# A four-layer graph network: the gate sums of its recurrent layer made in PSUM, and the work of all five engines in another order

## The chip, the cores and the metric

One Trainium2 chip, one core of it. The metric is the device time of one execution in microseconds (us), lower is better. The program is written at the level of engines: each of TensorE (PE), VectorE (DVE), ScalarE (ACT), GpSimd (POOL) and SyncE (SP, which issues the DMAs) runs its own list of instructions strictly in order, and they meet only at semaphores.

## What is computed

64 graphs of 128 nodes with 256 features go through four layers. Each layer's output is added to its input and normalised over the features. Cut to what matters:

```python
x = layernorm(x + (adj @ x) @ W0 + b0)                        # layer 0
h = x @ W1                                                    # layer 1: graph attention
e = leaky_relu(h @ a1 + (h @ a2).T) * adj
x = layernorm(x + elu(softmax(e) @ h + beta * h))
q, k, v = split(x @ wqkv)                                     # layer 2: 8 heads, masked by adj
o = softmax(mask(q @ k.T * scale)) @ v @ wp + bp
x = layernorm(x + o + layernorm(o) * gamma + lbeta)
h = x                                                         # layer 3: gated recurrent, 3 steps
for _ in range(3):
    a = adj @ h                                               # both halves of av are the same here
    z = sigmoid(av @ W3.T + b3 + h @ U3.T + c3)
    r = sigmoid(av @ W4.T + b4 + h @ U3.T + c3)
    v = tanh(av @ W5.T + b5 + (r * h) @ U5.T + c5)
    h = (1 - z) * h + z * v
x = layernorm(x + h)
```

Both gates, z and r, add the same product h @ U3.

## The kernel before

**Tiling.** The 64 graphs are cut into 16 groups of G = 4. The two feature blocks of 128 (KB = 2) are the k_ or o in the names. A 512-column product is one feature block of four graphs. Every fp32 product is made of three matmuls of split operands (`three`, lines 256 to 260: low x high, high x low, high x high), so a product "features" is 2 x 3 = 6 matmuls of 512 columns. PSUM has four two-bank tiles: CP (layers 0 and 1), MP (layer 2), GP and GQ (layer 3).

**Order.** The layers are a software pipeline. `run` (line 262 on) walks one list per engine, TENSOR_ORDER, SCALAR_ORDER, VECTOR_ORDER, POOL_ORDER and SYNC_ORDER, written out by hand at the top of the file, once for each iteration g = -4 to 15. An entry `g_u5.4+1` means: part `u5` of layer 3 (g), number 4, for group g+1. The prefixes are c (layers 0 and 1), m (layer 2) and g (layer 3). In the iterations -1 to 12 all three kinds are there; the iterations before and behind have a part of them.

**Layer 3 by parts.** n = 0 to 5 is step and block: n // 2 is the step, n % 2 the block. `a` (adjacency product) writes GP; ACT `a_hi` and DVE `a_lo` split it. `hu` (U3) writes GQ and ACT `hu_copy` (line 581) brings it to SBUF. `r` (W4) writes GP, DVE `r_sum_part` (line 851) adds hu, ACT `r_tanh_part` (line 586) follows, then DVE `rh` (861), ACT `r_hi` (591), DVE `r_lo` (867). `z` (W3) writes GQ over hu, DVE `z_sum_part` (line 872) adds hu, ACT `z_tanh_part` (596) follows. `v5` (W5) and `u5` (U5, needs both `r_lo`) add up in GP, ACT `hv_tanh` (603) follows, DVE `h_update` (879, 882, 885) makes the new h, PE `hn_turn` (1121) transposes it in GQ.

**The seam between two iterations.** The last normalisation of layer 2 (`x3_norm`, DVE line 833, named m_norm1.0 and .1) waits for POOL's `m_rstd`; behind it PE's `x3t` (m_x3t, line 944) transposes x3. ACT then copies it twice out of MP (`ht0_part` line 563, `h0_hi_part` line 569), and only then may `x2t` (m_x2t) write MP. POOL's `xb` (c_xb, line 413) and `keep_x3` (m_keep, line 450) are copies of 128x1024 with an operand added or multiplied. SP's `load_x` (c_load) waits for both y products and for xb of the group before; `spread_k` (m_spread) issues four DMAs.

Of the kernel before, what the change touches and what calls it, by code (L numbers as in the profile page):

```python
# [51 lines left out]
    c_yhi.0+3 c_yhi.1+3 m_vcopy.1+2 m_qhi.0+2 m_qhi.1+2 g_hucopy.1+1 g_norm+0 m_exp.0+2 g_rtanh.0+1  # L52
    c_norm0.0+3 m_exp.1+2 g_rtanh.1+1 c_norm0.1+3 g_rhi.0+1 g_rhi.1+1 g_ztanh.0+1 c_x1hi.0+3 c_x1hi.1+3
    m_exp.2+2 g_vtanh.0+1 g_ztanh.1+1 g_vtanh.1+1 m_ptcopy.0+2 m_ptcopy.1+2 c_hcopy.0+3 g_hhi.0+1
    c_hcopy.1+3 g_hncopy.0+1 m_ohi.0+2 g_hhi.1+1 m_exp.3+2 g_hncopy.1+1 g_ahi.2+1 c_hcopy.2+3 c_hcopy.3+3
    m_exp.4+2 g_ahi.3+1 g_hucopy.2+1 m_ptcopy.2+2 m_exp.5+2 m_ptcopy.3+2 g_hucopy.3+1 c_exp+3 g_rtanh.2+1
    m_ohi.1+2 g_rtanh.3+1 g_rhi.2+1 g_rhi.3+1 c_etcopy+3 m_exp.6+2 m_exp.7+2 c_eluexp.0+3 g_ztanh.2+1
    g_vtanh.2+1 m_ptcopy.4+2 m_ptcopy.5+2 m_ohi.2+2 g_hhi.2+1 g_ztanh.3+1 g_vtanh.3+1 m_ptcopy.6+2
    m_ptcopy.7+2 g_hncopy.2+1 m_ohi.3+2 g_ahi.4+1 g_hhi.3+1 g_hncopy.3+1 c_eluexp.1+3 c_norm1.0+3
    g_ahi.5+1 m_norm0.0+2 g_hucopy.4+1 g_hucopy.5+1 g_rtanh.4+1 m_norm0.1+2 g_rtanh.5+1 g_rhi.4+1  # L60
# [4 lines left out]
    c_ylo.0+3 c_ylo.1+3 g_stats+0 m_qlo.0+2 m_qlo.1+2 c_x1sum.0+3 c_stats.0+3 m_max.0+2 g_rsum.0+1
    c_x1sum.1+3 c_stats.1+3 m_max.1+2 g_rsum.1+1 g_zsum.0+1 g_rh.0+1 m_max.2+2 g_rh.1+1 m_prd.0+2
    m_prd.1+2 g_rlo.0+1 g_rlo.1+1 m_max.3+2 c_x1lo.0+3 g_zsum.1+1 c_x1lo.1+3 g_update.0+1 g_update.1+1
    m_olo.0+2 g_hlo.0+1 m_prd.2+2 g_hlo.1+1 m_max.4+2 m_max.5+2 g_alo.2+1 m_prd.3+2 g_alo.3+1 c_scores+3
    g_rsum.2+1 g_rsum.3+1 m_prd.4+2 m_prd.5+2 c_erd+3 m_olo.1+2 g_rh.2+1 g_rh.3+1 m_max.6+2 g_rlo.2+1
    m_max.7+2 g_rlo.3+1 c_eluin.0+3 m_prd.6+2 g_zsum.2+1 m_prd.7+2 c_eluout.0+3 g_update.2+1 g_zsum.3+1  # L70
    m_olo.2+2 g_hlo.2+1 c_stats.2+3 g_update.3+1 m_olo.3+2 c_eluin.1+3 g_alo.4+1 m_obias.0+2 g_hlo.3+1
    m_stats.0+2 m_obias.1+2 c_eluout.1+3 g_alo.5+1 m_stats.1+2 c_stats.3+3 g_rsum.4+1 m_x3sum.0+2
    g_rsum.5+1 g_rh.4+1 m_stats.2+2 g_rh.5+1 g_rlo.4+1 m_x3sum.1+2 g_rlo.5+1 m_stats.3+2 g_zsum.4+1
# [12 lines left out]
def gnn_stack(nc, x, adj, adj_t, w0, b0, w1, a_vec, beta, wqkv, wp, bp, gamma, lbeta,  # L86
# [5 lines left out]
    with ctx:  # L92
# [163 lines left out]
        def three(pe, dst, lhs, rhs, start, stop):  # L256

            pe.matmul(dst, lhs[0], rhs[1], start=start, stop=False)  # L258
            pe.matmul(dst, lhs[1], rhs[0], start=False, stop=False)  # L259
            return pe.matmul(dst, lhs[0], rhs[0], start=False, stop=stop)  # L260
# [900 lines left out]
```

## Time and profile before

| | us |
|---|---|
| median of 3 runs | 1556.54 (1550.92 to 1556.84) |
| profiled execution | 1557.64 |
| its span, first to last instruction | 1555.7 |
| outside the span | 1.9 |

| engine | busy us | share of the span | instructions |
|---|---|---|---|
| PE matmul | 1437.7 | 92% | 8768 |
| DVE | 1287.0 | 83% | 3824 |
| ACT | 1046.7 | 67% | 2716 |
| POOL | 600.9 | 39% | 843 |

A busy PE is not PE at its peak: matmuls overlap, so what counts is the distance from one start to the next, the pitch. A wait of an engine off the bound costs nothing by itself. The 1.9 us outside the span are launch and end.

### The profile page before, as it was taken

The page shows a single profiled execution, that of the slowest core. Times are in us where ns is not written, and L with a number is a line of the kernel's source. Part 1 is how long each engine was busy: PE and PEld are TensorE (multiplying, and loading weights), DVE is VectorE, ACT ScalarE, POOL GpSimd, SP SyncE. Part 2 cuts the span into 40 slices and gives each one's busy share as a digit, 9 for nine tenths or more (in the row PEclk, how much of TensorE's full clock was granted, in tenths as well). Part 3 has the DMA queues.
Part 4 walks back from the last instruction along what each step waited for, and adds up shares of the span by engine and source line. Part 5 has one row for each costly group of instructions (what it writes and reads, how often), then busy time and mean ns, then how long its engine had stood idle before and what let it go on. Part 6 is the DMA issues. An engine that isn't in the chain of part 4 may idle for free.

```text
span 1555.7 us, 27313 instructions
## 1 busy us (share of the span) xinstructions
PE 1437.7 (92%) x8768; PEld 1198.8 (77%) x8768; DVE 1287.0 (83%) x3824; ACT 1046.7 (67%) x2716; POOL 600.9 (39%) x843
## 2 busy tenths in 40 slices
...
DMA packets 41295, 39.90 MB, mean 26 GB/s; under 512 B 3777, under 2 KB 41153, under 8 KB 41153
## 3 DMA queue, kind: packets, MB, share of 16 engines
...
q8 instruction: 71, 1.16, 0.3%
q14 instruction: 72, 0.58, 0.1%
...
## 4 chain that ended last, share of the span: by engine, by line
PE 55%; DVE 27%; ACT 9%; issue 7%; POOL 1%; DMA 0%; SPq 0%; DVEq 0%; ACTq 0%; POOLq 0%
PE MP L258 6%; PE MP L260 5%; PE MP L259 5%; PE GP L258 4%; PE GP L260 4%; PE GP L259 4%; PE GQ L258 3%; PE GQ L259 3%; PE GQ L260 3%; PE GP L950 3%; DVE x L833 3%; DVE r_lo L867 3%; PE MP L944 2%; PE GQ L1121 2%; PE CP L258 2%
## 5 line engine op out<-in xcount | busy, mean ns | idle before, releaser
L431 POOL TENSOR_TENSOR p<-p,prd 128x512 f32<-128x512 f32 x128 | 163.4, 1291 | 306.3 <-DVE prd L804 306.3
L536 ACT ACTIVATE p<-p,pnm 128x128 f32<-128x128 f32 x512 | 199.2, 395 | 21.3 <-DVE pnm L798 20.3
L258 PE MATMUL GP<-a_lo,w_hi 128*128 128x512 f32 x384 | 156.3, 407 | 0.0
L260 PE MATMUL GP<-a_hi,w_hi 128*128 128x512 f32 x384 | 152.1, 396 | 0.0
L259 PE MATMUL GP<-a_hi,w_lo 128*128 128x512 f32 x384 | 151.8, 395 | 0.0
L380 POOL TENSOR_TENSOR gln_ve<-gln_mv,eps 128x4 f32<-128x4 f32 x16 | 3.2, 202 | 301.2 <-DVE gln_mv L705 301.2
L794 DVE CUSTOM_DVE_ANT_0 p<-MP,mask 128x128 f32<-128x128 f32 x512 | 118.1, 285 | 0.2 <-issue 0.2
L536 ACT ACTIVATION_READ_ACCUMULATOR p<-p,pnm 128x1 f32 x512 | 98.4, 192 | 0.0
L596 ACT ACTIVATE zt<-zt,bias_z 128x512 f32<-128x512 f32 x96 | 68.8, 717 | 43.7 <-DVE zt L872 43.2
L851 DVE TENSOR_TENSOR rt<-GP,hu 128x512 f32<-128x512 f32 x96 | 66.3, 690 | 34.5 <-PE GP L260 32.8
L861 DVE SCALAR_TENSOR_TENSOR rt<-rt,ht 128x512 f32<-128x512 f32 x96 | 89.2, 941 | 0.4 <-ACT rt L586 0.4
L867 DVE TENSOR_TENSOR r_lo<-rt,r_hi 128x512 fp32r<-128x512 f32 x96 | 86.3, 911 | 3.7 <-ACT r_hi L591 3.4
L603 ACT ACTIVATE hv<-GP,bias_v 128x512 f32<-128x512 f32 x96 | 65.3, 680 | 30.4 <-PE GP L260 28.6
L586 ACT ACTIVATE rt<-rt,bias_r 128x512 f32<-128x512 f32 x96 | 68.5, 715 | 25.1 <-DVE rt L851 25.1
L260 PEld LDWEIGHTS GP<-a_hi,w_hi 128*128 128x128 f32 x384 | 72.1, 188 | 17.0
L259 PEld LDWEIGHTS GP<-a_hi,w_lo 128*128 128x128 f32 x384 | 72.2, 188 | 16.4
L258 PEld LDWEIGHTS GP<-a_lo,w_hi 128*128 128x128 f32 x384 | 72.2, 188 | 16.1 <-DVE a_lo L845 0.4
L845 DVE TENSOR_TENSOR a_lo<-GP,a_hi 128x512 fp32r<-128x512 f32 x96 | 64.4, 685 | 22.4 <-ACT a_hi L576 22.4
L258 PE MATMUL CP<-w_lo,c_hi 128*128 128x256 f32 (+1 forms) x256 | 77.7, 304 | 5.5 <-DVE c_lo L724 4.1
L258 PE MATMUL GQ<-h_lo,u_hi 128*128 128x512 f32 x192 | 79.8, 416 | 1.9 <-DVE hv L897 1.8
L258 PE MATMUL GP<-r_lo,u_hi 128*128 128x512 f32 x192 | 78.8, 411 | 1.6 <-DVE r_lo L867 1.4
L581 ACT ACTIVATE hu<-GQ 128x512 f32<-128x512 f32 x96 | 55.3, 591 | 36.9 <-PE GQ L260 36.9
...
## 6 DMA issues: line engine op xcount, KB each, us to landing
kd_both<-k_both SPq DMA_DIRECT2D x128, 128.0 KB, 2.6
...
```

The lines of the kernel that those rows point to most:

```text
L258: pe.matmul(dst, lhs[0], rhs[1], start=start, stop=False)
L259: pe.matmul(dst, lhs[1], rhs[0], start=False, stop=False)
L260: return pe.matmul(dst, lhs[0], rhs[0], start=False, stop=stop)
L431: pool.tensor_tensor(p, p, prd[b % 2][:, block_heads(k_)].unsqueeze(2).to_broadcast((128, HB, N)), ALU.mult).then_inc(sc_norm, 1)
L536: last = act.activation(p[:, h_, :], p[:, h_, :], ACT.Exp, bias=pnm[b % 2][:, h_:h_ + 1], scale=SCALE, accum_out=pden[b % 2][:, h_:h_ + 1])
L586: act.activation(rt[:, k_, :, :], rt[:, k_, :, :], ACT.Tanh, bias=bias_r[:, k_:k_ + 1], scale=0.5).then_inc(r_tanh, 1)
L596: act.activation(zt[:, k_, :, :], zt[:, k_, :, :], ACT.Tanh, bias=bias_z[:, k_:k_ + 1], scale=0.5).then_inc(z_tanh, 1)
L603: act.activation(hv[:, k_, :, :], feat(GP)[:, k_, :, :], ACT.Tanh, bias=bias_v[:, k_:k_ + 1]).then_inc(hv_tanh, 1)
L794: last = dve.tensor_tensor_reduce(p[:, h_, :], heads(MP)[:, h_, :], mask[:, :], 1.0, LOWEST, ALU.add, ALU.max, pmax[b % 2][:, h_:h_ + 1])
L851: dve.tensor_tensor(rt[:, k_, :, :], feat(GP)[:, k_, :, :], hu[:, k_, :, :], ALU.add).then_inc(r_sum, 1)
L861: dve.scalar_tensor_tensor(out=rt[:, k_, :, :], in0=rt[:, k_, :, :], scalar=1.0, in1=before(n)[:, k_, :, :], op0=ALU.add, op1=ALU.mult).th ...
L867: dve.tensor_tensor(rlo[:, k_, :, :], rt[:, k_, :, :], rhi[:, k_, :, :], ALU.subtract).then_inc(rh_lo, 1)
```

## The change

The gate sums move into PSUM. `hu` leaves its accumulation open in GQ, `r` (W4) adds onto it there, and `r_tanh` reads GQ. Then `z` adds a product with W34 = W3 - W4 onto the same bank, which turns the sum hu + W4 a into hu + W3 a, and `z_tanh` reads GQ. `hu_copy`, `r_sum_part` and `z_sum_part` go with their semaphores. `z` now waits for `r_tanh`; `v5` waits for `a_lo` instead of `r_sum`; `hn_turn` no longer waits for `z_sum`. One subtraction of 128x512 is added once, at the start, to make W34, and ACT's `gate_weights` waits for it. All five orders are new. `c_y.0` with its split is done four groups ahead, near the end of an iteration; `g_u5.5` stands at the head of the next one; `m_keep` moves from +1 near the head of POOL's list to +2 at its end, ahead of the next `c_xb`; `m_spread.0` moves ahead of `c_load`.

```diff
 TENSOR_ORDER = """
-    c_y.0+3 m_x3t+1 g_a.0+1 g_a.1+1 m_x2t.0+2 m_x2t.1+2 c_y.1+3 g_turn.4+0 g_turn.5+0 m_k.0+2 m_k.1+2
-    g_hu.0+1 m_v.0+2 m_v.1+2 m_q.0+2 m_q.1+2 c_out0.0+3 g_hu.1+1 g_r.0+1 m_score.0+2 c_out0.1+3
...
-    m_turn.4+2 m_turn.5+2 g_z.3+1 m_mix.2+2 g_u5.3+1 g_turn.2+1 m_turn.6+2 m_turn.7+2 c_hp.1+3 m_mix.3+2
-    g_a.4+1 m_proj.0+2 g_turn.3+1 m_proj.1+2 g_a.5+1 g_hu.4+1 g_hu.5+1 g_r.4+1 g_r.5+1 g_v.4+1 g_z.4+1
-    g_z.5+1 g_v.5+1 g_u5.4+1 g_u5.5+1
+    g_u5.5+0 m_x3t+1 c_y.1+3 g_a.0+1 g_a.1+1 m_x2t.0+2 m_x2t.1+2 g_turn.4+0 g_turn.5+0 c_out0.0+3 m_k.0+2
+    m_k.1+2 g_hu.0+1 c_out0.1+3 m_v.0+2 m_v.1+2 g_hu.1+1 m_q.0+2 m_q.1+2 g_r.0+1 c_x1t.0+3 g_r.1+1 c_x1t.1+3
+    m_score.0+2 m_score.1+2 g_v.0+1 g_z.0+1 m_score.2+2 m_score.3+2 g_v.1+1 c_h.0+3 c_h.1+3 g_u5.0+1
+    m_turn.0+2 m_turn.1+2 g_u5.1+1 m_mix.0+2 g_z.1+1 g_turn.0+1 c_h.2+3 m_score.4+2 c_h.3+3 m_score.5+2
+    g_a.2+1 m_turn.2+2 g_turn.1+1 c_s2+3 g_hu.2+1 g_a.3+1 m_turn.3+2 g_hu.3+1 m_mix.1+2 g_r.2+1 g_r.3+1
+    m_score.6+2 m_score.7+2 g_z.2+1 m_turn.4+2 g_v.2+1 m_turn.5+2 g_v.3+1 c_et+3 g_u5.2+1 m_mix.2+2 c_hp.0+3
+    g_u5.3+1 g_z.3+1 m_turn.6+2 m_turn.7+2 g_turn.2+1 c_hp.1+3 m_mix.3+2 g_turn.3+1 g_a.4+1 g_a.5+1
+    m_proj.0+2 m_proj.1+2 g_hu.4+1 g_hu.5+1 c_y.0+4 g_r.4+1 g_r.5+1 g_v.5+1 g_v.4+1 g_z.4+1 g_z.5+1 g_u5.4+1
 """
 SCALAR_ORDER = """
...
+    c_eluexp.0+3 g_hhi.3+1 g_hncopy.3+1 m_ohi.3+2 c_eluexp.1+3 g_ahi.4+1 g_ahi.5+1 m_norm0.0+2 g_rtanh.4+1
+    g_rtanh.5+1 m_norm0.1+2 c_yhi.0+4 g_rhi.4+1 c_norm1.0+3 g_rhi.5+1 g_ztanh.4+1 g_ztanh.5+1 g_vtanh.4+1
+    c_norm1.1+3 g_vtanh.5+1 m_h0hi+2 m_ht+2 c_yhi.1+4 m_x2hi.0+3 m_x2hi.1+3
 """
 VECTOR_ORDER = """
...
+    g_update.3+1 g_hlo.2+1 c_eluin.1+3 g_hlo.3+1 m_olo.3+2 c_eluout.0+3 g_alo.4+1 m_obias.0+2 m_stats.0+2
+    m_obias.1+2 g_alo.5+1 m_stats.1+2 c_stats.2+3 c_eluout.1+3 c_stats.3+3 m_x3sum.0+2 g_rh.4+1 g_rh.5+1
+    m_stats.2+2 g_rlo.4+1 m_x3sum.1+2 g_rlo.5+1 m_stats.3+2 m_norm1.0+2 m_norm1.1+2 c_ylo.0+4 g_update.4+1
+    g_update.5+1 c_ylo.1+4 m_x2lo.0+3 m_x2lo.1+3 m_h0lo+2 g_res+1 m_klo.0+3 m_klo.1+3 g_alo.0+2 g_alo.1+2
+    g_stats+1 c_x1sum.0+4 c_stats.0+4 c_x1sum.1+4 c_stats.1+4 m_qlo.0+3 m_qlo.1+3
 """
 POOL_ORDER = """
-    c_xb+3 g_rstd+0 m_x2b+2 m_keep+1 c_rstd.0+3 c_rstd.1+3 m_pnorm.0+2 m_pnorm.1+2 m_pnorm.2+2 m_pnorm.3+2
...
+    c_xb+3 c_rstd.0+3 c_rstd.1+3 g_rstd+0 m_x2b+2 m_pnorm.0+2 m_pnorm.1+2 m_pnorm.2+2 m_pnorm.3+2
+    m_pnorm.4+2 m_pnorm.5+2 c_enorm+3 m_pnorm.6+2 m_pnorm.7+2 m_residual.0+2 m_rstd.0+2 m_residual.1+2
+    m_rstd.1+2 m_gamma.0+2 c_rstd.2+3 m_gamma.1+2 m_rstd.2+2 c_rstd.3+3 m_rstd.3+2 m_keep+2
 """
-SYNC_ORDER = "c_load+4 m_spread.0+2 g_store+0 m_spread.1+2"
+SYNC_ORDER = "m_spread.0+2 c_load+4 g_store+0 m_spread.1+2"
...
-            def hu_copy(g, n):
...
             def r_tanh_part(g, n):
                 k_ = n % KB
-                act.wait_ge(r_sum, step(g, n) + 1)
-                act.activation(rt[:, k_, :, :], rt[:, k_, :, :], ACT.Tanh, bias=bias_r[:, k_:k_ + 1], scale=0.5).then_inc(r_tanh, 1)
+                act.wait_ge(r_mm, step(g, n) + 1)
+                act.activation(rt[:, k_, :, :], feat(GQ)[:, k_, :, :], ACT.Tanh, bias=bias_r[:, k_:k_ + 1], scale=0.5).then_inc(r_tanh, 1)
...
-            def r_sum_part(g, n):
...
-            def z_sum_part(g, n):
...
-                features(GQ, o, U3, hhi, hlo).then_inc(hu_mm, 1)
+                features(GQ, o, U3, hhi, hlo, stop=False).then_inc(hu_mm, 1)
 
             def r(g, n):
...
-                features(GP, o, W4, ahi, alo).then_inc(r_mm, 1)
+                features(GQ, o, W4, ahi, alo, start=False).then_inc(r_mm, 1)
 
             def z(g, n):
                 o = n % KB
-                pe.wait_ge(hu_copied, step(g, n) + 1)
-                pe.wait_ge(a_lo, step(g, n - o) + KB)
-                features(GQ, o, W3, ahi, alo).then_inc(z_mm, 1)
+                pe.wait_ge(r_tanh, step(g, n) + 1)
+                features(GQ, o, W34, ahi, alo, start=False, shared=True).then_inc(z_mm, 1)
 
             def v5(g, n):
-                pe.wait_ge(r_sum, step(g, n) + 1)
+                pe.wait_ge(a_lo, step(g, n - n % KB) + KB)
                 features(GP, n % KB, W5, ahi, alo, stop=False)
```

## Rows read from the trace of the kernel before

**Rows 1.** Stretches: length; busy PE, PEld, DVE, ACT, POOL; granted clock; DMA share; GB/s.
```profile
672.30:762.40 90.10, 87.76 (x550) 73.38 (x549) 79.72 (x238) 64.70 (x170) 37.66 (x52) 1.00 0.10 25
...
1483.50:1555.70 72.20, 53.61 (x230) 41.88 (x228) 37.19 (x68) 29.99 (x50) 4.87 (x9) 0.85 0.05 15
```
**Rows 2.** PE in order of time: start, us, line, tiles, count, idle before and releaser.
```profile
673.41 1.05 PE L950 MATMUL CP<-adjt_s,xin 128*128 128x128 f32 x8
675.69 1.09 PE L944 MATMUL MP<-ident,x 128*128 128x128 f32 x8 [1.23 <-DVE x L833]
676.62 1.95 PE L950 MATMUL GP<-adjt_s,x 128*128 128x128 f32 x16
678.91 1.06 PE L944 MATMUL MP<-ident,x 128*128 128x128 f32 x8 [0.33 <-ACT h_hi L569]
679.81 1.06 PE L950 MATMUL CP<-adjt_s,xin 128*128 128x128 f32 x8
680.70 1.04 PE L1121 MATMUL GQ<-ident,ht 128*128 128x128 f32 x8
```
**Rows 3.** The same view near the iteration's end and at the next head.
```profile
740.38 0.66 PE L1121 MATMUL GQ<-ident,ht 128*128 128x128 f32 x4
741.40 1.06 PE L1049 MATMUL MP<-ident,p 128*128 128x128 f32 x8 [0.37 <-DVE k_both L809]
...
743.85 1.16 PE L950 MATMUL GP<-adjt_s,hn 128*128 128x128 f32 x8
745.29 0.38 PE L258 MATMUL MP<-wp_lo,k_both 128*128 128x256 f32 x1 [0.28 <-DVE k_both L809]
...
752.35 0.39 PE L258 MATMUL GP<-a_lo,w_hi 128*128 128x512 f32 x1
...
755.15 0.39 PE L258 MATMUL GP<-a_lo,w_hi 128*128 128x512 f32 x1
...
763.55 1.05 PE L950 MATMUL CP<-adjt_s,xin 128*128 128x128 f32 x8
```
**Rows 4.** Groups by line and shape in 672.3 to 762.4: busy us, mean ns, idle before.
```profile
L851 DVE TENSOR_TENSOR rt<-GP,hu 128x512 f32<-128x512 f32 x6 | 4.2, 692 | 1.4 <-PE GP L260 1.3
L872 DVE TENSOR_TENSOR zt<-GQ,hu 128x512 f32<-128x512 f32 x6 | 4.0, 674 | 0.0
L581 ACT ACTIVATE hu<-GQ 128x512 f32<-128x512 f32 x6 | 3.5, 592 | 2.0 <-PE GQ L260 2.0
L586 ACT ACTIVATE rt<-rt,bias_r 128x512 f32<-128x512 f32 x6 | 4.3, 714 | 1.3 <-DVE rt L851 1.3
```
**Rows 5.** DVE in order of time at the seam of two full iterations.
```profile
760.23 0.74 DVE L702 BATCH_NORM_STATS2 mln_bn<-on 128x6 f32<-128x256 f32 x2
...
761.17 1.26 DVE L872 TENSOR_TENSOR zt<-GQ,hu 128x512 f32<-128x512 f32 x2
762.34 3.43 DVE L833 TENSOR_SCALAR x<-on,mln_rs,mln_mr 128x256 f32<-128x256 f32 x4
```
**Rows 6.** POOL in order of time at the same seam.
```profile
761.40 0.20 POOL L380 TENSOR_TENSOR mln_ve<-mln_mv,eps 128x2 f32<-128x2 f32 x1 [0.87 <-DVE mln_mv L705]
...
762.47 0.33 POOL L386 TENSOR_TENSOR mln_mr<-mln_nm,mln_rs 128x2 f32<-128x2 f32 x1
762.75 2.54 POOL L413 TENSOR_TENSOR x<-xin,b_s 128x1024 f32<-128x1024 f32 x1
```
**Rows 7.** DVE line 833 in iteration 13's head, with no c_xb, and in the prologue.
```profile
1393.44 1.37 DVE L833 TENSOR_SCALAR x<-on,mln_rs,mln_mr 128x256 f32<-128x256 f32 x4
...
127.54 4.75 DVE L833 TENSOR_SCALAR x<-on,mln_rs,mln_mr 128x256 f32<-128x256 f32 x2 [1.01 <-POOL mln_mr L386]
```
**Rows 8.** The last group's recurrence: chain that ended last, start, us, what.
```profile
1494.55 0.70 ACT hv L603
...
1501.05 0.79 PE GQ L258
```
**Rows 9.** Two-SBUF-input DVE work while POOL's p_norm runs (704.86 to 707.35).
```profile
705.09 2.81 DVE L867 TENSOR_TENSOR r_lo<-rt,r_hi 128x512 fp32r<-128x512 f32 x2 [0.24 <-ACT r_hi L591]
```

More of the change, by code:

```diff
@@ L50 @@
+    m_proj.0+2 m_proj.1+2 g_hu.4+1 g_hu.5+1 c_y.0+4 g_r.4+1 g_r.5+1 g_v.5+1 g_v.4+1 g_z.4+1 g_z.5+1 g_u5.4+1
 """
 SCALAR_ORDER = """
[L52 to L60, printed above, removed]
@@ L61 @@
-    c_norm1.1+3 g_rhi.5+1 g_ztanh.4+1 g_vtanh.4+1 g_vtanh.5+1 g_ztanh.5+1 m_ht+2 m_h0hi+2 m_x2hi.0+3
-    m_x2hi.1+3 g_ahi.0+2 m_khi.0+3 m_khi.1+3 g_ahi.1+2 g_hucopy.0+2 m_vcopy.0+3
+    m_khi.0+2 g_ahi.0+1 g_ahi.1+1 m_khi.1+2 m_vcopy.0+2 m_vcopy.1+2 c_norm0.0+3 c_norm0.1+3 m_qhi.0+2
+    m_qhi.1+2 c_x1hi.0+3 g_norm+0 g_rtanh.0+1 c_x1hi.1+3 g_rtanh.1+1 g_rhi.0+1 m_exp.0+2 g_rhi.1+1 m_exp.1+2
+    m_exp.2+2 g_vtanh.0+1 m_ptcopy.0+2 m_ptcopy.1+2 g_ztanh.0+1 c_hcopy.0+3 g_vtanh.1+1 c_hcopy.1+3
+    m_ohi.0+2 g_ztanh.1+1 g_hhi.0+1 c_hcopy.2+3 g_hncopy.0+1 g_hhi.1+1 m_exp.3+2 c_hcopy.3+3 g_hncopy.1+1
@@ L63 @@
+    c_norm1.1+3 g_vtanh.5+1 m_h0hi+2 m_ht+2 c_yhi.1+4 m_x2hi.0+3 m_x2hi.1+3
 """
 VECTOR_ORDER = """
[L65 to L73, printed above, removed]
@@ L74 @@
-    g_zsum.5+1 m_norm1.0+2 m_norm1.1+2 g_update.4+1 g_update.5+1 m_x2lo.0+3 m_x2lo.1+3 m_h0lo+2 g_res+1
-    m_klo.0+3 m_klo.1+3 g_alo.0+2 g_alo.1+2
+    g_rh.0+1 c_x1lo.0+3 m_max.0+2 m_max.1+2 g_rh.1+1 c_x1lo.1+3 g_rlo.0+1 g_rlo.1+1 m_prd.0+2 m_max.2+2
+    m_prd.1+2 m_max.3+2 m_prd.2+2 g_update.0+1 m_olo.0+2 g_update.1+1 m_max.4+2 g_hlo.0+1 g_hlo.1+1
+    m_prd.3+2 m_max.5+2 c_scores+3 g_alo.2+1 g_alo.3+1 m_olo.1+2 m_prd.4+2 g_rh.2+1 m_prd.5+2 m_max.6+2
+    g_rh.3+1 c_erd+3 m_max.7+2 g_rlo.2+1 g_rlo.3+1 m_prd.6+2 m_prd.7+2 g_update.2+1 m_olo.2+2 c_eluin.0+3
@@ L103, in gnn_stack @@
         W0, WQ, WK, WV, WP = (pair(n, [128, KB, D]) for n in ("w0", "wq", "wk", "wv", "wp"))
-        W3, W4, W5, U3, U5 = (pair(n, [128, KB, D]) for n in ("w3", "w4", "w5", "u3", "u5"))
+        W34, W4, W5, U3, U5 = (pair(n, [128, KB, D]) for n in ("w34", "w4", "w5", "u3", "u5"))
         W1 = pair("w1", [128, KB, D + 2])
```

56 lines of the change are left out of this document (22 added, 34 removed).

## The prediction

> **What bounds the kernel now.** I read the busy time by stretch first. A full iteration takes 90.1 us; in it PE is busy 87.8, DVE 79.7, ACT 64.7, POOL 37.7, and the granted clock is 1.00 [rows 1]. The 14 iterations -1 to 12 look alike, so the kernel is 14 x 90.1 us plus two ends. Then PE in order of time, by starts: two products `r.4` and `r.5`, 12 matmuls, take 2.80 us, so a product is 1.40 [rows 3], and nearly all of the iteration runs at such a pitch. c_y.0 begins at 673.41 and again at 763.55, 90.14 later [rows 2, 3]. PE is the bound, and what is to be had is where its starts lie further apart than its work:
>
> - c_y.0 is .89 of work (as c_y.1, 679.81 to 680.70), so it ends at 674.30; x3t starts at 675.69: 1.39 lost, released by DVE line 833 [rows 2].
> - a.0 and a.1 from 676.62 are 1.78; x2t starts at 678.91: 0.51 lost, released by ACT's copy of h0 [rows 2].
> - turn.2 from 740.38 is .36, m_turn.6 starts at 741.40: 0.66. a.4 from 743.85 is .89, proj.0 starts at 745.29: 0.55 [rows 3].
> - Five smaller ones, in front of u5.0, m_mix.1, m_mix.2, g_turn.2 and m_mix.3, add about 0.7 (an estimate from the same view).
>
> Together 3.8 us of 90.1. So 86.3 is the floor of an iteration as long as PE's instructions stay the same, and they do: the new list has the same 87 entries, and also the same 15 places where a product follows a transpose or a small matmul (counted in both lists). The change can take at most 3.8 x 14 = 53 us out of the middle.
>
> **What is removed.** Per iteration DVE loses 6 r_sum and 6 z_sum, 4.2 + 4.0 = 8.2 us busy; ACT loses 6 hu_copy, 3.5 us [rows 4]. r_tanh and z_tanh read PSUM instead of SBUF; line 586 takes 714 ns from SBUF, the copy of line 581 from PSUM 592 [rows 4]; between these bounds I take no gain. None of the 11.7 us is on the path by itself, as neither engine is the bound. It counts where a chain through DVE or ACT ends in one of the gaps above.
>
> **The seam, where most is lost.** Before, DVE is without a pause from the first r_sum to norm1: stats.3 begins at 760.23 and two z_sum follow, then norm1 begins at 762.34 and takes 3.43 for its four operations [rows 5]. POOL's last m_rstd is 761.40 to 762.80, and c_xb starts at 762.75 and takes 2.54 beside norm1 [rows 6]. In iteration 13, where no c_xb is left, the same four take 1.37 [rows 7]; so 2.06 of the 3.43 is c_xb. In the prologue norm1.1 alone takes 4.75 [rows 7].
>
> In the new order m_keep is ahead of c_xb and waits for norm1 (m_done) and for g_res. So POOL cannot be copying while norm1 runs, and norm1 is 1.4. Now the chain, counted from the end of `r.5` on PE. ACT: r_tanh.5 until 0.9, m_norm0.1 1.9 (two of .6, less overlap), c_yhi.0 2.4, g_rhi.4 3.0, c_norm1.0 4.0, g_rhi.5 4.6. DVE: g_rlo.5 5.4 (with a semaphore), m_stats.3 6.3 (0.94: 760.23 to 761.17) [rows 5], m_norm1.0 7.0 beside POOL's m_rstd.3, which ends at 7.9 (1.55 after the statistics), m_norm1.1 8.6. PE meanwhile has v.5, v.4, z.4, z.5, u5.4 and u5.5, six products of 1.40: 8.4. Waits left at x3t: 0.3, against 1.39. The two new positions on PE cost this place nothing: c_y.0's 0.89 of cover is replaced by the order itself, and its input load (SP's c_load, issued once c_xb has run) lands some 60 us before it is wanted.
>
> Behind x3t PE now has c_y.1 as well as a.0 and a.1, 2.7 us; ACT's two copies of MP need 2.2 (x3t ends at 676.62, x2t starts at 678.91) [rows 2]. The 0.51 goes. Next late is c_out0.0, which needs c_ylo.1 behind both updates on DVE: about 5.4 us after norm1.1 against 5.3 of PE work; I put 0.2.
>
> **The rest of the iteration.** Of the gaps there, the new list puts z.3, m_turn.6 and m_turn.7 ahead of g_turn.2, and g_turn.3, a.4 and a.5 (2.1 us) between m_mix.3 and proj.0, where a.4 (.89) stood alone. I followed every wait of the new lists in the same way, with durations of the same views. Places that stay tight: r.2, as g_alo.2/.3 are now behind c_scores on DVE (0 to 0.8, I take 0.4); c_hp.0 and m_mix.3, behind ACT's queue (0 to 0.4, 0.2); g_turn.3, behind z_tanh.3 and the update (0 to 0.6, 0.3); proj.0, behind hlo.3 and olo.3 (0 to 0.6, 0.3). With 0.3 and 0.2 from the seam that is 1.7 left. The new wait of z for r_tanh has at least one other product between in each step, so PE finds it done; behind it on PE would queue everything.
>
> Gain per iteration 3.8 - 1.7 = 2.1; 14 of them 29. Bounds: nothing left, 53; everything that is not c_xb's stays and r.2's wait is added, 3.8 - 3.0 = 0.8 each, 11.
>
> **The ends.** Prologue: norm1.1 goes from 4.75 to about .7, -4.1, with PE idle behind it; W34's subtraction is one DVE operation of 128x512, 0.7 with its wait, ahead of group 0's softmax reciprocal: +0.7; the other moves there between -3 and +3, taken as 0. Together -3. Iteration 13: the seam is free there already, so -1. Epilogue: the last group runs alone, at a mean clock of 0.85 [rows 1]; from one step's first v_tanh to the next step's hu are 6.5 us (1494.55 to 1501.05) [rows 8]. The new list ends u5.0 one product earlier in step 0 and z is out of the way in step 1: 1.4 each, -3; bounds 0 and -6.
>
> Sum against the profiled execution: 1557.6 - 29 - 3 - 1 - 3 = 1521.6. The profile is 1.1 above the median of the runs, so as a median **1521**.
>
> **The rivals.**
>
> 1. *Floor (0.14).* The small waits vanish too: PE has no gaps of note. 53 + 7 + a little from the ends = 61: 1496. For it: DVE's load falls from 79.7 to 71.5 of 90. Against: in-order queues with several near ties.
>
> 2. *The port bites at the tail (0.14).* While POOL's p_norm runs, two r_lo take 2.81 instead of 1.3 [rows 9]. In the new tail rh.4, rh.5, rlo.4, x3sum.1 and rlo.5 lie beside gamma.1, m_rstd.2 and c_rstd.3. If two of them lose 0.75 each as there [rows 9], x3t waits 1.4 longer than I think, and 14 x 1.1 of the gain goes (the rest is in slack): 1536. The Trainium skill, page "SBUF — State Buffer", section "SBUF: two separate sides", has this as a rule: GpSimd and a Vector operation with two SBUF inputs or in a two-port mode share one pair under an exclusive lock, and the loser waits for the whole instruction. By that rule such an operation could lose all of its neighbour's time, not a part of it, which points to this rival rather than to my sum.
>
> 3. *No change (0.07).* The waits only move: another chain of ACT or DVE closes at 89.6 to 90.1, for example ACT's queue, now with the tanh of PSUM directly behind each product. 1548 to 1557. Against: three of the five large gaps have a named cause that is gone.
>
> 4. *Slower (0.07): m_keep in front of c_xb.* POOL's head is blocked until g_res, some 9 us after norm1; keep (1.9) and xb (2.54) follow, and DVE's c_x1sum.0 waits for xb. Queued behind it on DVE are c_stats.0, c_x1sum.1, c_stats.1 and both m_qlo, and PE's score.0 waits for these. By my count xb is done 0.6 us ahead of c_x1sum.0's turn. It decides from there: each us beyond is a us of PE per iteration, and from 0.6 + 2.1 + 0.5 = 3.2 us of delay the kernel is over 0.5% slower than before. At 4 us it would be 1557 + 14 x 1.3 - 7, about 1568.
>
> That the change does something other than it says has no chance of note: the removed instructions are plain in it.
>
> **Numbers.** Forecast 0.58, the rivals 0.14, 0.14, 0.07, 0.07. The range that leaves out 2 in 10 goes from 1500 (nearly the floor) to 1542 (beyond rival 2). A measurement of this kernel tells about 0.5%, 8 us, from no change: faster means below 1549. Faster 0.58 + 0.14 + 0.14 = 0.86, within 0.07 + 0.01 = 0.08, slower 0.06.
>
> **What would show it.** In the trace after: an iteration of 88.0 us; line 833's four operations at 1.4 us in every iteration and POOL's x_kept ahead of c_xb; x3t within 0.3 of the last u5 matmul; x2t without a wait; the clock still 1.00. DVE at 71 to 72 us and ACT at 61 per iteration. I am wrong if DVE line 730 idles for POOL (rival 4), if lines 861 and 867 keep a mean above 900 ns in the tail (rival 2), or if PE's largest waits stand at r.2, g_turn.3 or proj.0 with over 1 us each.

## The result and the profile after

The changed kernel takes 1489.3 us (median of 4 runs, 1487.3 to 1489.8) against 1556.4 of the kernel before on the same chip: a ratio of 0.958, interval 0.957 to 0.960. That is 67 us less; the forecast was 36 less, and 1489 lies below its range. The direction held, and so did the mechanism at the seam; the size was too small. (1556.4 is the median of four runs; the three of the table above give 1556.5.)

The profiled execution has a span of 1487.9 us against 1555.7. I split the 67.8 at two marks on PE, the first x3t of the pipeline and the x3t 14 iterations later, at the head of iteration 13:

| part | before | after | difference | forecast |
|---|---|---|---|---|
| start to the first x3t | 132.4 | 116.3 | -16.0 | -3 |
| 14 iterations | 1262.5 (90.2 each) | 1217.0 (86.9 each) | -45.5 | -29 |
| iteration 13 and the epilogue | 160.8 | 154.6 | -6.2 | -4 |

The stretch of one iteration after, with the columns of [rows 1]:

```profile
640.10:726.90 86.80, 86.61 (x551) 73.13 (x550) 67.97 (x226) 60.80 (x164) 34.23 (x52) 1.00 0.10 26
```

PE has the same 550 matmuls and is busy nearly all of the time. DVE fell by 11.7 us and ACT by 3.9. POOL fell by 3.4 although it lost no instruction: its eight `p_norm` alone are busy 8.3 us instead of 10.3. The seam on PE, by starts, against [rows 2]:

```profile
724.33 0.40 PE L256 MATMUL GP<-r_hi,u_hi 128*128 128x512 f32 x1
724.91 1.09 PE L926 MATMUL MP<-ident,x 128*128 128x128 f32 x8 [0.19 <-DVE x L826]
725.84 1.06 PE L932 MATMUL CP<-adjt_s,xin 128*128 128x128 f32 x8
726.74 1.95 PE L932 MATMUL GP<-adjt_s,x 128*128 128x128 f32 x16
728.52 1.04 PE L926 MATMUL MP<-ident,x 128*128 128x128 f32 x8
```

A u5 matmul has a pitch of 0.23, so x3t comes 0.35 later than it could (1.39 before), and x2t waits for nothing. On DVE and POOL at the same seam, against [rows 5, 6]:

```profile
722.20 0.76 DVE L826 TENSOR_SCALAR x<-on,mln_rs,mln_mr 128x256 f32<-128x256 f32 x2
724.12 0.73 DVE L826 TENSOR_SCALAR x<-on,mln_rs,mln_mr 128x256 f32<-128x256 f32 x2 [1.17 <-POOL mln_mr L382]
```
```profile
723.89 0.20 POOL L382 TENSOR_TENSOR mln_mr<-mln_nm,mln_rs 128x2 f32<-128x2 f32 x1
733.97 1.90 POOL L446 TENSOR_TENSOR x_kept<-x,one 128x1024 f32<-128x1024 f32 x1 [9.88 <-DVE hv L879]
735.82 2.41 POOL L409 TENSOR_TENSOR x<-xin,b_s 128x1024 f32<-128x1024 f32 x1
```

POOL blocks on `x_kept` for 9.88 us, and `c_xb` follows only then. The four normalisations take 0.76 + 0.73 = 1.5 instead of 3.43. Some groups by line and shape of the stretch (busy us, mean ns, idle before), of the same view as [rows 4]:

```profile
L854 DVE TENSOR_TENSOR r_lo<-rt,r_hi 128x512 fp32r<-128x512 f32 x6 | 4.3, 726 | 1.2 <-ACT r_hi L582 1.1
L848 DVE SCALAR_TENSOR_TENSOR rt<-rt,ht 128x512 f32<-128x512 f32 x6 | 4.0, 686 | 4.5 <-ACT rt L577 4.5
L826 DVE TENSOR_SCALAR x<-on,mln_rs,mln_mr 128x256 f32<-128x256 f32 x4 | 1.5, 415 | 1.2 <-POOL mln_mr L382 1.2
...
L577 ACT ACTIVATE rt<-GQ,bias_r 128x512 f32<-128x512 f32 x6 | 4.1, 682 | 3.2 <-PE GQ L256 3.2
```

The two groups of the reset gate's path in one full iteration of the kernel before, for comparison (lines 861 and 867 are there what 848 and 854 are after):

```profile
L861 DVE SCALAR_TENSOR_TENSOR rt<-rt,ht 128x512 f32<-128x512 f32 x6 | 5.7, 962 | 0.0
L867 DVE TENSOR_TENSOR r_lo<-rt,r_hi 128x512 fp32r<-128x512 f32 x6 | 5.5, 936 | 0.2 <-ACT r_hi L591 0.2
```

`rh` went from 962 to 686 ns in the mean and `r_lo` from 936 to 726. These are DVE operations with two SBUF inputs, and the means hide that only five of the twelve were slow: `r_lo.0`, `r_lo.1` [rows 9], `rh.2` and `rh.3` lay beside POOL's `p_norm` and took 1.2 to 1.5 us each, `rh.5` beside `m_gamma` took 0.99; the other seven took 0.68. Before, the two `rh` of step 1 on DVE and what runs on POOL:

```profile
727.92 2.66 DVE L861 SCALAR_TENSOR_TENSOR rt<-rt,ht 128x512 f32<-128x512 f32 x2
```
```profile
728.54 2.93 POOL L431 TENSOR_TENSOR p<-p,prd 128x512 f32<-128x512 f32 x2
```

After, none of the twelve is beside `p_norm`; `r_lo.4`, beside `m_gamma`, takes 0.89. Part of the load moved on: the first operation of the first update is now the one beside `p_norm`, 1.27 instead of 0.68.

```profile
672.35 1.27 DVE L861 TENSOR_TENSOR hv<-hv,ht 128x512 f32<-128x512 f32 x1 [0.40 <-ACT hv L594]
```

What is left, 2.3 us of DVE's work per iteration, is relief which the sum did not have. The tanh out of PSUM costs 682 ns against 714 out of SBUF, no gain to speak of, as taken.

### The profile page after: what moved, and what is told of

It is laid out like the page before. It is cut to its first block, busy times and chain, and to the rows that moved or that the text cites. A ratio compares the mean times of both kernels' runs of the same rounds, so it can differ in the third digit from the quotient of the medians.

```text
span 1487.9 us, 26738 instructions
## 1 busy us (share of the span) xinstructions
PE 1408.5 (95%) x8768; PEld 1183.8 (80%) x8768; DVE 1103.0 (74%) x3633; ACT 984.1 (66%) x2620; POOL 552.6 (37%) x843
## 4 chain that ended last, share of the span: by engine, by line
PE 68%; POOL 11%; DVE 10%; issue 6%; ACT 3%; DMA 0%; SPq 0%; POOLq 0%; ACTq 0%; DVEq 0%
PE GQ L254 7%; PE GQ L256 6%; PE GQ L255 6%; PE MP L254 5%; PE MP L256 5%; PE MP L255 5%; PE GP L254 4%; PE GP L255 4%; PE GP L256 4%; PE GP L932 4%; PE MP L1031 3%; PE CP L254 2%; PE MP L926 2%; POOL on L439 2%; PE CP L256 2%
## 5 line engine op out<-in xcount | busy, mean ns | idle before, releaser
L254 PE MATMUL GQ<-a_lo,w_hi 128*128 128x512 f32 x384 | 157.4, 410 | 0.0
L256 PE MATMUL GQ<-a_hi,w_hi 128*128 128x512 f32 x384 | 151.9, 395 | 0.0
L255 PE MATMUL GQ<-a_hi,w_lo 128*128 128x512 f32 x384 | 151.5, 395 | 0.0
L787 DVE CUSTOM_DVE_ANT_0 p<-MP,mask 128x128 f32<-128x128 f32 x512 | 118.0, 285 | 1.1 <-issue 1.1
L434 POOL TENSOR_TENSOR x2b<-ob,x2b 128x512 f32<-128x512 f32 x32 | 41.4, 1293 | 168.9 <-DVE ob L809 168.9
L577 ACT ACTIVATE rt<-GQ,bias_r 128x512 f32<-128x512 f32 x96 | 65.3, 682 | 53.1 <-PE GQ L256 53.1
L861 DVE TENSOR_TENSOR hv<-hv,ht 128x512 f32<-128x512 f32 x96 | 74.7, 779 | 32.0 <-ACT hv L594 32.0
L254 PEld LDWEIGHTS GQ<-a_lo,w_hi 128*128 128x128 f32 x384 | 72.2, 188 | 21.6 <-DVE a_lo L838 3.4
L256 PEld LDWEIGHTS GQ<-a_hi,w_hi 128*128 128x128 f32 x384 | 72.1, 188 | 17.6
L255 PEld LDWEIGHTS GQ<-a_hi,w_lo 128*128 128x128 f32 x384 | 72.2, 188 | 15.0
L587 ACT ACTIVATE zt<-GQ,bias_z 128x512 f32<-128x512 f32 x96 | 65.8, 685 | 27.8 <-PE GQ L256 27.5
```

The source lines that it names most:

```text
L254: pe.matmul(dst, lhs[0], rhs[1], start=start, stop=False, skip_group_check=shared)
L255: pe.matmul(dst, lhs[1], rhs[0], start=False, stop=False, skip_group_check=shared)
L577: act.activation(rt[:, k_, :, :], feat(GQ)[:, k_, :, :], ACT.Tanh, bias=bias_r[:, k_:k_ + 1], scale=0.5).then_inc(r_tanh, 1)
L587: act.activation(zt[:, k_, :, :], feat(GQ)[:, k_, :, :], ACT.Tanh, bias=bias_z[:, k_:k_ + 1], scale=0.5).then_inc(z_tanh, 1)
L787: last = dve.tensor_tensor_reduce(p[:, h_, :], heads(MP)[:, h_, :], mask[:, :], 1.0, LOWEST, ALU.add, ALU.max, pmax[b % 2][:, h_:h_ + 1])
L861: dve.tensor_tensor(v_, v_, h_, ALU.subtract).then_inc(hv_diff, 1)
```

## The experiments

All kernels were timed against the kernel before on their own chip, where it took 1552.9 (the first four below), 1551.5 (`c_y.0` late, layer 0 late, and the two added loads) and 1552.6 (the rest). A gain in us is counted from these, and from 1556.4 only for the changed kernel itself; the ratios are the safer comparison. Periods are read from one trace each. "Period" is the distance of two x3t on PE in the middle of the run: 90.1 before, 86.8 after. "First x3t" is the length of the prologue: 132.4 before, 116.3 after.

### One part alone in the old lists

**The sums in PSUM and nothing else**: after's parts of layer 3 and W34, with before's five lists less the entries of the removed copies and sums.

```
 SCALAR_ORDER  -g_hucopy.0..5
 VECTOR_ORDER  -g_rsum.0..5  -g_zsum.0..5
```

> The gate sums in PSUM alone: the five lists of the kernel before, with only the removed entries taken out. Theory A (the removed DVE and ACT work itself closes the gaps): at the seam DVE has 2.4 us less ahead of norm1, so the 1.39 us at x3t goes, and most of the 1.5 us around g_turn.2, m_turn.6 and proj.0; c_xb still lies beside norm1 (3.4 us for the four). 14 x 2.5 = 35 us less than before: about 1521. Theory B (the new lists bring the gain, the sums only allow them): only the 1.39 at x3t goes, 14 x 1.4 = 20 us less: about 1536, and the prologue up to the first x3t stays at 132 us. Theory C (the lists alone): no more than 5 us less.

Measured: 1562.1, ratio 1.005 (1.003 to 1.007), period 90.5, first x3t 131.7. The removal of 8.2 us of DVE and 3.5 us of ACT work per iteration makes this kernel 9 us slower. Theories A and B both let x3t's wait go, and it stayed; of the three only C, which gave the removal alone next to nothing, is not contradicted. The seam on PE is as it was:

```profile
674.77 1.05 PE L929 MATMUL CP<-adjt_s,xin 128*128 128x128 f32 x8
677.04 1.09 PE L923 MATMUL MP<-ident,x 128*128 128x128 f32 x8 [1.22 <-DVE x L823]
```

and the groups of DVE in a full iteration of this kernel show why:

```profile
L851 DVE TENSOR_TENSOR r_lo<-rt,r_hi 128x512 fp32r<-128x512 f32 x6 | 5.6, 950 | 0.2 <-ACT r_hi L579 0.2
...
L823 DVE TENSOR_SCALAR x<-on,mln_rs,mln_mr 128x256 f32<-128x256 f32 x4 | 3.5, 915 | 1.0 <-POOL mln_mr L379 1.0
```

DVE now idles 1.0 us for POOL's `m_rstd` and then still needs 3.5 for norm1. What ends the seam is not how much DVE has to do but when POOL's statistics come and what POOL does beside norm1.

**`m_keep` alone**, in the kernel before:

```diff
 POOL_ORDER
-    c_xb+3 g_rstd+0 m_x2b+2 m_keep+1 ...
+    c_xb+3 g_rstd+0 m_x2b+2 ... m_rstd.3+2 m_keep+2
```

> The kernel before with one entry moved: m_keep from +1 near the head of POOL's list to +2 at its end, ahead of the next c_xb. If c_xb beside norm1 is what made norm1 3.43 us: the four take 1.4 us in every iteration, x3t's 1.39 us wait is gone, and the prologue's 4.75 us becomes 0.7: 14 x 1.4 + 4 = 23 us less, about 1533. If norm1's length had nothing to do with c_xb: no change, 1556. If the wait behind m_keep hurts (c_x1sum late): slower than before, and DVE waits for POOL's line 413.

Measured: 1532.4, ratio 0.986 (0.983 to 0.989), period 88.7, first x3t 125.9, as expected. One entry moved on one engine gives about 20 us. On DVE and PE:

```profile
746.79 1.37 DVE L833 TENSOR_SCALAR x<-on,mln_rs,mln_mr 128x256 f32<-128x256 f32 x4
```
```profile
747.99 1.05 PE L950 MATMUL CP<-adjt_s,xin 128*128 128x128 f32 x8
748.88 1.04 PE L944 MATMUL MP<-ident,x 128*128 128x128 f32 x8
752.04 1.06 PE L944 MATMUL MP<-ident,x 128*128 128x128 f32 x8 [0.33 <-ACT h_hi L569]
```

Norm1 is 1.37 as in iteration 13 [rows 7], x3t directly follows c_y.0 (0.89), and x2t's wait is left: 1.4 off the period, the first of the gaps.

**Both together:**

> Both together, the lists otherwise those of the kernel before. Theory A: both act on the same wait at x3t, so it adds only the prologue's 4 us to the sums alone: about 1517. If the two were independent: the sum of both gains, some 50 us less, 1506. What then remains to the changed kernel's 1489 is what the new lists bring: by my theory some 25 us, of which 11 us in the prologue.

Measured: 1538.7, ratio 0.990 (0.987 to 0.993), period 89.0, first x3t 129.2. Both expectations (1517 and 1506) missed, because the sums in PSUM again add nothing: 0.3 us per iteration and 3.3 us in the prologue are lost against `m_keep` alone, though the two intervals overlap.

### One part taken out of the new kernel

**`m_keep` back at its old place** (`+1`, behind `m_x2b`), so that `c_xb` is again directly behind `m_rstd.3`:

```diff
 POOL_ORDER
-    c_xb+3 c_rstd.0+3 c_rstd.1+3 g_rstd+0 m_x2b+2 m_pnorm.0+2 ... m_rstd.3+2 m_keep+2
+    c_xb+3 c_rstd.0+3 c_rstd.1+3 g_rstd+0 m_x2b+2 m_keep+1 m_pnorm.0+2 ... m_rstd.3+2
```

> The changed kernel with m_keep back at its old place (+1, behind m_x2b), so that c_xb is free to run beside norm1 again. If the port is the cause: line 826's four operations take over 3 us again, x3t waits about 2 us longer in each of 13 iterations (c_xb starts with the last m_rstd, which is why only part of norm1 is hit) and the prologue is 4 us longer: 1489 + 13 x 1.8 + 4 = about 1516. If the new lists have the slack to hide it: under 1495.

Measured: 1520.5, ratio 0.979 (0.976 to 0.981), period 88.8, first x3t 118.0; about 1516 was expected if `c_xb` is the cause. PE, DVE and POOL:

```profile
653.85 1.09 PE L926 MATMUL MP<-ident,x 128*128 128x128 f32 x8 [2.19 <-DVE x L826]
```
```profile
649.13 0.76 DVE L826 TENSOR_SCALAR x<-on,mln_rs,mln_mr 128x256 f32<-128x256 f32 x2
651.05 2.75 DVE L826 TENSOR_SCALAR x<-on,mln_rs,mln_mr 128x256 f32<-128x256 f32 x2 [1.16 <-POOL mln_mr L382]
```
```profile
650.96 2.36 POOL L409 TENSOR_TENSOR x<-xin,b_s 128x1024 f32<-128x1024 f32 x1
```

The first pair of operations, with nothing long on POOL, takes 0.76; the second, which begins 0.1 us behind `c_xb` and ends 0.5 behind its end, takes 2.75. The 2.0 us appear whole in x3t's wait (2.19 against 0.19) and in the period (+2.0).

**`c_y.0` back at the head:** PE `c_y.0+3`, ACT and DVE with its split, and the load, all else as after.

> The changed kernel with c_y.0 back at the head (+3, between g_u5.5 and m_x3t), its split (c_yhi.0, c_ylo.0) just ahead of that of c_y.1. Theory A (c_y.0 four groups ahead is worth nothing by itself, it is the same 0.9 us of PE work elsewhere): its 0.9 us covers the 0.35 us that x3t still waits; iteration 86.4 to 86.8 us, 1484 to 1490. Theory B (having the y product out of the head is what emptied the head): c_out0.0 then waits for c_ylo, an iteration of 87.3 or more, 1497 or above.

Measured: 1497.1, ratio 0.964 (0.963 to 0.966), period 87.2, first x3t 115.6. Four groups ahead is worth 0.4 us per iteration, and 4 to 8 us in all (the changed kernel took 1489.3 on one chip and 1493.2 on another). The time is that of theory B but its mechanism is not seen: c_out0.0 doesn't wait; PE waits 0.20 for r_lo at u5.4 and 0.16 at x3t.

**Layer 0's other work back at the old places:** `c_out0`, `c_x1t` on PE, their sums, statistics and splits on DVE, the normalisation and copy on ACT, `c_rstd.0`/`.1` on POOL.

```diff
 TENSOR_ORDER
-    g_turn.5+0 c_out0.0+3 m_k.0+2 m_k.1+2 g_hu.0+1 c_out0.1+3 m_v.0+2 ... g_r.0+1 c_x1t.0+3 g_r.1+1 c_x1t.1+3 m_score.0+2
+    g_turn.5+0 m_k.0+2 ... m_q.1+2 c_out0.0+3 g_r.0+1 g_r.1+1 m_score.0+2 c_out0.1+3 ... m_score.3+2 c_x1t.0+3 c_x1t.1+3
```

> The changed kernel with layer 0's second product and the transposes behind it (c_out0, c_x1t, with their DVE, ACT and POOL parts) back at the places they had between layer 2's parts in the lists before. Theory A (these stood between group 0's scores and its softmax, and held it up where no layer 3 work covers): first x3t at 127 instead of 116 us, iterations unchanged to +0.3: 1489 + 11 + 2 = 1502. Theory B (the prologue's gain is from elsewhere): x3t stays at 116 to 118, total below 1493.

Measured: 1553.4, ratio 1.000 (0.999 to 1.002), period 90.7, first x3t 124.4. Theory A was right on the prologue, but gave the iterations 0.3 at most, and they lose 3.9. With the sums in PSUM and `m_keep` moved, it is no faster than the kernel before. PE's waits in one iteration:

```profile
672.30 1.09 PE L923 MATMUL MP<-ident,x 128*128 128x128 f32 x8 [0.72 <-DVE x L823]
...
678.95 0.50 PE L251 MATMUL MP<-f_lo,wk_hi 128*128 128x512 f32 x1 [1.12 <-DVE f_lo L767]
...
703.46 1.09 PE L923 MATMUL CP<-ident,x 128*128 128x128 f32 x8 [1.82 <-ACT x L457]
```

k.0 comes right behind the transposes, where c_out0.0 gave cover for the split of x2 (0 wait after, 1.12 here), and c_x1t.0 waits for layer 0's normalisation. So c_out0.0 has two uses at its new place: it starts its own long chain early, and it hides another. `rh` and `r_lo` are as short here as in the changed kernel (0.68 to 0.89), so short operations alone don't give the short iteration.

**Layer 0's work forward in the old lists**, with `m_keep` moved and the sums still on DVE:

> The kernel before with m_keep at the end of POOL's list (as e_keep) and layer 0's work moved forward as in the changed kernel: c_y.1 behind m_x3t, c_out0 around m_k and g_hu.0, c_x1t in front of the scores, with their ACT, DVE and POOL parts; the gate sums stay on DVE. Theory A (the place of layer 0 is worth 8 us in the prologue and some us in each iteration whatever the gates do): first x3t at 117 instead of 126 us, iteration 87.5 instead of 88.7, about 1506. Theory B (it needs the DVE time that the sums in PSUM free): prologue 117, where no layer 3 runs, but iterations of 88.7 or more: 1524 or above.

Measured: 1558.4, ratio 1.002 (1.000 to 1.003), period 90.6, first x3t 125.6 (117 was expected). Against 88.7 without that move it is a loss of 1.9 per iteration; PE's largest wait is 1.60 at u5.0, for `r_lo.1`, which takes 1.48 us beside `p_norm`. Nearly the same move is worth 3.9 us per iteration in the new lists and costs 1.9 in the old ones. That is an interaction, not a sum of parts. It isn't a pure test of the sums: this kernel keeps before's order of the rest, and the new lists in full with the sums still on DVE were not run.

### DVE's load given back

**Behind each `a_lo` of steps 0 and 1, two more subtractions of its kind**, 0.6 us each by pitch, 4.8 us per group. They write tiles that nobody reads; PE's `v5` waits for them, so that they are done before GP is written again.

```diff
                 dve.tensor_tensor(alo[:, k_, :, :], feat(GP)[:, k_, :, :], ahi[:, k_, :, :], ALU.subtract).then_inc(a_lo, 1)
+                if n < 4:
+                    dve.tensor_tensor(hu[:, k_, :, :], feat(GP)[:, k_, :, :], ahi[:, k_, :, :], ALU.subtract).then_inc(a_more, 1)
+                    dve.tensor_tensor(more[:, k_, :, :], feat(GP)[:, k_, :, :], ahi[:, k_, :, :], ALU.subtract).then_inc(a_more, 1)
...
             def v5(g, n):
                 pe.wait_ge(a_lo, step(g, n - n % KB) + KB)
+                if n < 4:
+                    pe.wait_ge(a_more, 8 * g + 4 * (n // KB) + 4)
```

> The same addition behind each a_lo of n = 0 to 3: 8 x 0.6 = 4.8 us of DVE work per group outside the seam. Theory A (DVE has slack there: 68 of 86.8 us busy): at most 0.5 us per iteration, 1489 to 1496. Theory B (DVE's load as such sets the time): more than e_tail_load costs, above 1515.

Measured: 1521.5, ratio 0.980 (0.979 to 0.982), period 89.1. PE's two large waits are 1.39 in front of c_x1t and 0.74 at r.2, whose `a_lo.3` now has two added operations ahead of it; `v5` doesn't wait:

```profile
699.29 0.51 PE L256 MATMUL GQ<-a_lo,w_hi 128*128 128x512 f32 x1 [0.74 <-DVE a_lo L840]
...
760.74 0.66 PE L931 MATMUL CP<-ident,x 128*128 128x128 f32 x4 [1.39 <-ACT x L462]
```

4.8 us of work on an engine that idles 19 of 86.8 us cost 2.3 per iteration. Theory A had at most 0.5. Theory B had the time, but not that the same work costs still more in the tail:

**The same behind the two `a_lo` of step 2** (`n >= 4`), 2.4 us per group in the tail:

> The changed kernel with DVE work added in the last step only: behind each a_lo of n = 4 and 5 two more subtractions of the same operands into tiles nobody reads, 4 x 0.6 = 2.4 us per group ahead of the seam, as much as the two r_sum and two z_sum that are gone there. Theory A (in the new lists the seam is bound by DVE's queue, so that the removed sums are what closes it): norm1 starts about 1.9 us later, x3t waits 2.2 instead of 0.35, 14 x 1.9 = 26 us more: 1515. Theory B (POOL sets the seam, DVE's load matters little, as with the sums alone in the old lists): under 1495.

Measured: 1562.4, ratio 1.007 (1.005 to 1.009), period 92.2, first x3t 116.8. Theory A was right in kind, but had 1515; the cost is nearly three times that. PE, and the clock (last three numbers of a stretch: granted clock, DMA share, GB/s):

```profile
749.91 0.40 PE L258 MATMUL GQ<-a_hi,w_hi 128*128 128x512 f32 x1
753.27 0.80 PE L256 MATMUL GP<-r_lo,u_hi 128*128 128x512 f32 x1 [2.96 <-DVE r_lo L859]
753.86 0.63 PE L257 MATMUL GP<-r_hi,u_lo 128*128 128x512 f32 x1
754.28 0.63 PE L258 MATMUL GP<-r_hi,u_hi 128*128 128x512 f32 x1
```
```profile
745.00:752.00 7.00, 5.31 (x23) 3.94 (x21) 6.88 (x16) 3.98 (x9) 4.68 (x7) 1.00 0.01 2
752.00:758.50 6.50, 5.23 (x12) 4.07 (x13) 4.70 (x14) 2.86 (x6) 4.32 (x12) 0.54 0.00 0
758.50:765.00 6.50, 6.50 (x56) 6.45 (x55) 5.26 (x10) 4.21 (x6) 0.00 (x0) 0.94 0.00 1
```

2.4 us of DVE work cost 5.4: PE starts 3.1 us late for r_lo, and the twelve u5 matmuls behind it run at a pitch of 0.43 instead of 0.23, at a granted clock near one half, 2.5 us more. Part of the wait comes from POOL:

```profile
748.10 2.38 DVE L853 SCALAR_TENSOR_TENSOR rt<-rt,ht 128x512 f32<-128x512 f32 x2
```
```profile
747.59 1.75 POOL L441 TENSOR_TENSOR on<-on,gamma_s 128x512 f32<-128x512 f32 x1
```

The two `rh` have slid beside `m_gamma` and take 2.38, against 1.28 for the pair in the changed kernel.

### Small edits of the new lists

**`m_rstd.3` ahead of `c_rstd.3` on POOL**, against the last 0.19 of wait:

> The changed kernel with POOL's m_rstd.3 ahead of c_rstd.3. In the trace after, m_rstd.3 starts 0.45 us after its statistics because c_rstd.3 is before it, and norm1.1 waits 1.17 us for it. If this is what x3t still waits for: 0.3 us less in each of 14 iterations, about 1485. If c_norm1.1 on ACT, now later, holds up the tanh behind it: 1489 to 1495.

**The same, with `g_r.1` ahead of `c_x1t.0` and `g_v.2` ahead of `m_turn.4` on PE:**

> e_rstd_swap, and PE's list with g_r.1 ahead of c_x1t.0 and g_v.2 ahead of m_turn.4, so that a product follows a transpose at 13 instead of 15 places. A product's first matmul behind a transpose starts the second 0.31 us later instead of 0.23: 2 x 0.08 x 14 = 2 us less, about 1483. If the transposes are needed where they were (their ACT and DVE parts wait longer): 1486 or more.

**The new kernel again on the same chip:**

> The changed kernel itself, on the same chip as the two above, as their base: 1489.

Measured: 1492.9 with the first edit and 1493.2 without, ratios 0.960 and 0.961 with intervals that overlap: no difference, where 3 to 4 us were expected. x3t's wait goes and x2t then starts 0.4 later. With the two PE entries moved it is 1517.8, ratio 0.977 (0.975 to 0.979), period 88.8, where a gain of 2 us in all was expected. 2 us per iteration are gone: PE waits 0.52 and 0.16 for `pmax` at two scores, 0.38 at x2t; the rest is small. Which of the two entries does it was not taken apart. No version was found that beats the new kernel.

## Why the forecast was right in kind and short in size

**The bound and the floor: right.** I put the floor of an iteration at 86.3 with PE's instructions unchanged. The period is 86.8, and PE is the bound.

**The seam: right in mechanism, nearly exact in size.** Norm1 1.4 forecast, 1.5 measured; x3t 0.3 late forecast, 0.35 measured; x2t without a wait, as forecast. That `m_keep` in front of `c_xb` is what does it is shown twice: put in alone it gives 1.4 per iteration, taken out alone it costs 2.0. The 0.2 that I put at c_out0.0 was nothing: it doesn't wait.

**What the removal is worth: right as put.** I gave the 11.7 us no value of their own. Alone in the old lists they are worth less than nothing (+0.3 to +0.4 per iteration). They count through the lists: give back 4.8 us in the middle and 2.3 of the 3.3 gained are lost, give back 2.4 in the tail and more than all is lost. Why the sums in PSUM cost 0.3 to 0.4 in the old lists I read from small waits only (a z that starts 0.3 late for r_tanh, and ACT's queue in front of m_mix, 0.39); that is not shown by a run of its own.

**The rest of the iteration: this is the step that failed.** I took 1.7 us as left, 0.5 of it at the seam and 1.2 at r.2, c_hp.0, g_turn.3 and proj.0. After, none of the four has a wait. The period is 0.5 above the floor, 0.35 of it at x3t: 86.8 instead of 88.0, and 14 x 1.2 = 17 us, the whole miss in the middle. Two of the four really are near ties: r.2 starts 0.06 after `a_lo.3` has ended and proj.0 0.11 after the last `olo`; c_hp.0 has 0.4 to spare and g_turn.3 0.5. That they fell on the good side by a tenth of a microsecond is in part luck.

Why they did is only argued. I followed the new lists with durations of the old ones, and there five operations of the reset gate's path were slow because of POOL's neighbour. The twelve `rh` and `r_lo` take 8.5 us in all after and 11.4 before, 2.9 less; the first update, now itself beside `p_norm`, gives 0.6 back. `rh.2` and `rh.3`, 1.4 us shorter together, lie ahead of g_turn.3 and proj.0, and `r_lo.0` and `r_lo.1`, 1.5 shorter, ahead of r.2. That is more than the spare time at r.2, g_turn.3 or proj.0, so it can account for these three. The middle values that I took between 0 and a bound were all too high, and where they rest on the same durations they erred together. How much each place owes to the shorter operations, and how much to its new position, was not taken apart by a run; at c_hp.0, behind ACT's queue, the durations may have no part.

Two smaller errors in the same part: DVE's busy time came to 68.0, not to the 71 to 72 I gave, but 1.9 of that difference is norm1, which I had forecast to shrink and left out of this number. And the sign for rival 2, a mean of `rh` and `r_lo` above 900 ns in the tail, was no test: the slow ones lie in steps 0 and 1, and in the tail three of the four took 0.68 before as well.

**The prologue: wrong by 13 us.** I had -3: -4.1 for norm1 beside `c_xb`, +0.7 for W34, and "between -3 and +3, taken as 0" for the order of the rest. The first is right for the operation itself, which takes 0.73 after, but what it is worth depends on the rest: moving `m_keep` alone in the old lists brings 6.5 us in the prologue, and moving it back in the new ones costs 1.6. The +0.7 was not measured by a run. The last was the mistake. With layer 0's work at its old places and all else new, the first x3t stands at 124.4 instead of 116.3: 8 of the 16 us. Before, PE waits in the prologue for layer 0's normalisation (its only work then, as layer 3 isn't there to fill in), and transposes of `p` queue behind it:

```profile
75.62 0.40 PE L260 MATMUL MP<-kd_both,f_hi 128*128 128x512 f32 x1
77.92 1.97 PE L944 MATMUL CP<-ident,x 128*128 128x128 f32 x8 [1.91 <-ACT x L464]
79.69 1.91 PE L1049 MATMUL MP<-ident,p 128*128 128x128 f32 x8
...
81.68 0.42 PE L259 MATMUL CP<-w_hi,c_lo 128*128 128x258 f32 x1
81.90 0.42 PE L260 MATMUL CP<-w_hi,c_hi 128*128 128x258 f32 x1
```

and after, the products of layer 1 behind it (`CP<-w_hi`, 128x258) run already at 75.6, with a pitch of 0.13 where it is 0.22 before:

```profile
75.56 0.29 PE L255 MATMUL CP<-w_hi,c_lo 128*128 128x258 f32 x1
75.69 0.28 PE L256 MATMUL CP<-w_hi,c_hi 128*128 128x258 f32 x1
```

The stretches from 60 to 90 us, before and then after, show it as the granted clock:

```profile
60.00:90.00 30.00, 24.62 (x150) 20.67 (x149) 16.74 (x87) 19.03 (x67) 6.10 (x12) 0.89 0.22 52
```
```profile
60.00:90.00 30.00, 24.38 (x168) 18.76 (x166) 19.04 (x111) 21.96 (x85) 11.00 (x16) 1.00 0.23 54
```

The granted clock is 0.89 before and 1.00 after; with layer 0's work late it is 0.85. In a sparse stretch the order decides a chain of latencies, and the clock moves with it; I had looked at it for norm1 alone. How the 8 us divide between the chain and the clock was not separated. How the other 8 divide stays open. The old lists with `m_keep` moved have their first x3t at 125.9 and with layer 0's work forward as well at 125.6, so that move by itself does nothing there either.

**The ends:** -6.2 for iteration 13 and the epilogue against -4, within the bounds given.

**The rivals.** The floor (1496) was the nearest, and below it the prologue made the rest: 1557.6 - 45.5 - 16.0 - 6.2 = 1489.9. "No change" did not come, but it wasn't far off: three kernels with large parts of the change in them measure 1.000 to 1.005. "The port bites at the tail" did not come in the new kernel, where `rh` and `r_lo` have means of 0.69 and 0.73 and only `r_lo.4` is slowed, to 0.89; 2.4 us more of DVE work there bring it about, with 2.38 for two `rh`. Its mechanism, by which a DVE operation waits while POOL's large operation runs, is the 2.75 above: the Trainium skill, page "SBUF — State Buffer", section "SBUF: two separate sides", has the shared port under an exclusive lock, and the measured 2.75 (0.7 of work and 2.0 of `c_xb`'s 2.36) agrees with a wait for nearly the whole operation. The Trainium skill ties the lock there to two SBUF inputs or a two-port mode; norm1 has one input, and no run here shows its mode. "Slower by `m_keep`" did not come: POOL's 9.88 us of blocking cost nothing that DVE or PE show.
